# A two-layer kernel on one core: four token-block sums made by GpSimd instead of VectorE

## The chip, the cores and the metric

The kernel runs on one core of one Trainium2 chip. The metric is device time in microseconds (us), of which three runs were taken. A profile of one further execution gives the rows below. Engines are called TensorE (PE in the rows), VectorE (DVE), ScalarE (ACT), GpSimd (POOL) and SyncE (SP, which issues the DMAs).

## The reference

The input is 2048 tokens of 512 features. First layer: a 512x512 weight with a block mask, a residual and a layer norm. Second layer: a gated network with 1792 inner features whose three weights are built from a difference, then a residual and a layer norm.

```python
def _binary_diff_weight(w, base):
    d = w - base
    coeff = jnp.mean(jnp.abs(d))
    return base + coeff * jnp.sign(d)
...
W1 = _binary_diff_weight(w1, mean_w1)
W2 = _binary_diff_weight(w2, mean_w2)
W3 = _binary_diff_weight(w3, mean_w3)
gate = jnp.einsum('bsh,ih->bsi', hidden_states, W1)
up = jnp.einsum('bsh,ih->bsi', hidden_states, W3)
h = jax.nn.silu(gate) * up
return jnp.einsum('bsi,hi->bsh', h, W2)
...
x = L0_attn_data
x = _layernorm(x + _L0_attn_ref(x, L0_attn_weight, L0_attn_mask), axis=-1)
x = _layernorm(x + _L0_ffn_ref(x, L0_ffn_w1, L0_ffn_mean_w1, L0_ffn_w2, L0_ffn_mean_w2, L0_ffn_w3, L0_ffn_mean_w3), axis=-1)
```

## The kernel before, in words

All engines' programs are written out by hand, with semaphores between them; each engine runs its own list in order, so the order of the code is the order of the work. Every product is made of three TensorE products of a high and a low part: ScalarE rounds an operand to its high part (helper `copy`, line 560), and VectorE subtracts that from the operand for the low part.

The gate and up products run in 28 **blocks** k. A block is 256 inner features (a **unit** u of W1 or of W3) by 1024 tokens (a **pair** p of two groups of 512). Blocks 0 to 4 are plain: four products Q11, Q22, Q21 and Q12 into four PSUM banks. From block 5 on a block takes seven products instead of eight, from sums and differences of the four quarters of each operand (a Strassen scheme): S1 to S4 on the weight side, T1 to T4 on the token side. Its seven **parts** are written in `PARTS`; in block 5 parts 0 and 1 use banks 0 and 1, part 2 bank 2. Block 5 is the first that uses unit 3, of pair 0; block 6 is the first Strassen block of pair 1.

The token side of pair p is made once. ScalarE's `x1_parts` copies the turned tokens out of PSUM in eight fills, twice each: to the high part and, in full, to `x1_ops_raw` (semaphore `x1_kept[p]`, 8 at the end). From these come four sums, each a subtraction of 128x1024 fp32 with both operands in SBUF, in `t_part` (lines 928 to 936):

```python
if step == T_SUM3:
    dve.wait_ge(x1_kept[p], 8)
    ...
    dve.tensor_tensor(t4_hi, t2_hi, t1_lo, ALU.subtract).then_inc(done, 1)
if step == T_SUM1:
    dve.tensor_tensor(t1_lo, t1_lo, t1_hi, ALU.subtract).then_inc(done, 1)
```

SUM2 needs SUM1, SUM4 needs SUM2. Then, for T2, T1, T3 and T4 in turn, ScalarE makes the high part (`t_upper`, steps T2_HI, T1_HI, T3_HI, T4_HI) and VectorE the low part (T2_LO at line 939, T1_LO at 942, T3_LO at 945, T4_LO at 948). T2_HI waits for SUM4, T1_HI for T2_LO, T4_HI for T3_LO.

What stands around the change, in the order of each engine's list:

- VectorE, end of block 2 and block 3: SUM4 of pair 0, the last x1_lower of pair 1 (line 916, one operand in PSUM), multiply(2, Q12), T2_LO(0), two build_rows of unit 3 (line 908), T1_LO(0), T3_LO(0), T4_LO(0), the four sums of pair 1, plain_lower_rest (lines 964 and 966). Block 4: w_sums(3) (lines 977 to 989), A_LO (991), multiply(4, Q11), A_REST (995), T2_LO(1), multiply(4, Q22), T1_LO(1), multiply(4, Q21) (line 1068), and then multiply(4, Q12).
- ScalarE, block 3: T2_HI(0), sign(3), silu(3, Q11), T1_HI(0), T3_HI(0), silu(3, Q22), T4_HI(0), silu(3, Q21), plain_upper_rest, T2_HI(1). Then silu(3, Q12) and block 4: w_copy(3), on whose result w_sums(3) waits, w_hi(3), w_hi_rest(3), T1_HI(1), sign(4).
- GpSimd: after the sixteen layer-norm roots (lines 515 to 522) unit_difference(3) and (4) (line 525, 128x1024, both operands in SBUF), then the w2 pieces (line 547, 128x448) with unit_difference(5) and so on between them, each behind its load.
- TensorE: block 5 needs `multiply(4, q)` to have read bank q before it writes there (`claim_bank`), A_LO(3) ahead of part 0 and A_REST(3) ahead of part 1.
- SyncE: block 4's results go out (`store_h`) behind the multiplies, and load_unit(5) stands behind those stores.

Of the kernel before, what the change touches and what calls it, by code (L numbers as in the profile page):

```python
# [24 lines left out]
ALU = mybir.AluOpType  # L25
# [3 lines left out]
HI, LO = 0, 1  # L29
# [15 lines left out]
B11, B21, B22, T1, T2, T3, T4 = range(7)  # L45
# [35 lines left out]
T_SUM3, T_SUM1, T_SUM2, T_SUM4, T2_LO, T1_LO, T3_LO, T4_LO = range(1, 9)  # L81
# [3 lines left out]
PIECES = IC // 2  # L85
# [113 lines left out]
def build(nc, x_in, attn_w, attn_mask, w1, mean_w1, w2, mean_w2, w3, mean_w3, out):  # L199
# [6 lines left out]
    with ctx:  # L206
# [3 lines left out]
        def at(name, kb, shape, dtype):  # L210
            return nc.alloc_sbuf_tensor_at(name, shape, dtype, offset=base + kb * KB)
# [5 lines left out]
        x_raw = [at(f"x1_ops_raw_{p}", (X0_AT, X1_AT)[p], [P, 7, 2, 2, GROUP], FP32) for p in range(PAIRS)]  # L217
# [24 lines left out]
        def piece(m, k):  # L242
            if k == 0:
                return raw[:, m]
            if m == W1 and k < 5:
                return w1_pieces[:, k - 1]
            if m == W3 and k == 2:
                return w3_piece_2[:]
            return shared_pieces[:, {(W1, 5): 1, (W1, 6): 2, (W3, 1): 3, (W3, 3): 1, (W3, 4): 2, (W3, 5): 0, (W3, 6): 3}[m, k]]
# [5 lines left out]
        def w2_raw(j):  # L255
            return w2_pair(j // 2)[:, :, :, j % 2 * P:j % 2 * P + P]
# [31 lines left out]
        def sem(name):  # L288
            return ctx.enter_context(nc.semaphore(name))
# [11 lines left out]
        pool_diffed, dve_diffed, abs_summed = sem("pool_diffed"), sem("dve_diffed"), sem("abs_summed")  # L301
        sums_turned, scale_step, scale_ready = sem("sums_turned"), sem("scale_step"), sem("scale_ready")
        x1_turned, x1_hi, x1_kept, x1_lo = ([sem(f"{n}_{p}") for p in range(PAIRS)] for n in ("x1_turned", "x1_hi", "x1_kept", "x1_lo"))
        t_hi, t_step = ([sem(f"{n}_{p}") for p in range(PAIRS)] for n in ("t_hi", "t_step"))
# [187 lines left out]
        @block.gpsimd  # L492
        def _(pool):
            pool.memset(ident[:], 0.0).then_inc(consts_ready, 1)
            pool.memset(block_ones[:], 0.0).then_inc(consts_ready, 1)
            pool.memset(ones[:], 1.0).then_inc(consts_ready, 1)
            pool.memset(minus_half[:], -0.5).then_inc(consts_ready, 1)
            pool.memset(epsilon[:], EPS).then_inc(consts_ready, 1)
            pool.memset(minus_one[:], -1.0).then_inc(consts_ready, 1)
            pool.wait_ge(consts_ready, 6)  # L500
            for b in range(P // BLOCK):
                part = slice(b * BLOCK, (b + 1) * BLOCK)
                pool.memset(block_ones[part, part], 1.0).then_inc(consts_ready, 1)
            pool.wait_ge(consts_ready, 6 + P // BLOCK)
            pool.affine_select(out=ident[:], in_=ident[:], compare_op=ALU.not_equal, fill=1.0, base=0,
                               pattern=[[-1, P]], channel_multiplier=1).then_inc(consts_ready, 1)

            def root(n):

                a = n % TPG  # L510
                one = slice(a, a + 1)
                pool.wait_ge(moments_done, n + 1)
                steps = 2 * min(n, TILES) + max(n - TILES, 0)
                if n < TILES:
                    pool.tensor_tensor(minus_mean[:, one], moments[:, a, 0:1], minus_one[:], ALU.mult).then_inc(root_step, 1)
                    steps += 1
                pool.tensor_tensor(var_eps[:, one], moments[:, a, 1:2], epsilon[:], ALU.add).then_inc(root_step, 1)  # L517
                pool.wait_ge(root_step, steps + 1)
                pool.tensor_tensor(rstd[:, one], var_eps[:, one], minus_half[:], ALU.pow).then_inc(rstd_ready, 1)
                if n < TILES:  # L520
                    pool.wait_ge(rstd_ready, 2 * n + 1)
                    pool.tensor_tensor(shift[:, one], minus_mean[:, one], rstd[:, one], ALU.mult).then_inc(rstd_ready, 1)

            def subtract(part, done):
                pool.tensor_tensor(part[:, :, DIFF, :], part[:, :, DIFF, :], part[:, :, BASE, :], ALU.subtract).then_inc(done, 1)  # L525

            def subtract_piece(m, k):
                pool.wait_ge(piece_loaded[m][k], 32)
                subtract(piece(m, k), pool_diffed)

            def unit_difference(u):
                pool.wait_ge(raw_loaded[u % 2], 32 * (u // 2))
                subtract(raw[:, u % 2], raw_diffed)

            for t in range(TILES):
                if t in POOL_BEFORE_ROOT:
                    subtract_piece(*POOL_BEFORE_ROOT[t])
                root(t)
            unit_difference(3)
            unit_difference(4)  # L540
            for k in range(4, 20):
                if k % 2 == 1:
                    unit_difference((k + 5) // 2)
                c = k - 4
                part = w2_piece[:, c % W2_RING]
                pool.wait_ge(w2p_loaded[c % W2_RING], 32 * (c // W2_RING + 1))
                pool.tensor_tensor(part[:, DIFF, :], part[:, DIFF, :], part[:, BASE, :], ALU.subtract).then_inc(w2p_diffed, 1)  # L547
            unit_difference(UNITS - 1)
            for j in range(IC):
                part = w2_raw(j)  # L550
                pool.wait_ge(w2_loaded[j // 2 % 4], 32 * (j // W2_SLOTS + 1))
                pool.tensor_tensor(part[:, DIFF], part[:, DIFF], part[:, BASE], ALU.subtract).then_inc(w2_diffed, 1)  # L552
            for t in range(TILES):
                root(TILES + t)
# [281 lines left out]
        def _(dve):  # L836
# [81 lines left out]
            def t_part(p, step):  # L918
                o, r, done = x_ops[p], x_raw[p], t_step[p]
                t1_hi, t1_lo, t2_hi, t2_lo = r[:, T1, :, HI, :], r[:, T1, :, LO, :], r[:, T2, :, HI, :], r[:, T2, :, LO, :]  # L920
                t4_hi, t4_lo = r[:, T4, :, HI, :], r[:, T4, :, LO, :]
                if step == T_SUM3:
                    dve.wait_ge(x1_kept[p], 8)
                    if p == 0:
                        dve.wait_ge(abs_summed, 5)
                    else:
                        dve.wait_ge(abs_summed, 2 * PIECES)
                    dve.tensor_tensor(t4_hi, t2_hi, t1_lo, ALU.subtract).then_inc(done, 1)  # L928
                if step == T_SUM1:
                    dve.tensor_tensor(t1_lo, t1_lo, t1_hi, ALU.subtract).then_inc(done, 1)  # L930
                if step == T_SUM2:
                    dve.wait_ge(done, T_SUM1)
                    dve.tensor_tensor(t1_hi, t2_hi, t1_lo, ALU.subtract).then_inc(done, 1)
                if step == T_SUM4:
                    dve.wait_ge(done, T_SUM2)
                    dve.tensor_tensor(t4_lo, t2_lo, t1_hi, ALU.subtract).then_inc(done, 1)
                if step == T2_LO:
                    dve.wait_ge(t_hi[p], T2_HI)
                    dve.tensor_tensor(o[:, T2, :, LO, :], t1_hi, o[:, T2, :, HI, :].bitcast(FP32), ALU.subtract).then_inc(done, 1)  # L939
                if step == T1_LO:  # L940
                    dve.wait_ge(t_hi[p], T1_HI)
                    dve.tensor_tensor(o[:, T1, :, LO, :], t1_lo, o[:, T1, :, HI, :].bitcast(FP32), ALU.subtract).then_inc(done, 1)
                if step == T3_LO:
                    dve.wait_ge(t_hi[p], T3_HI)
                    dve.tensor_tensor(o[:, T3, :, LO, :], t4_hi, o[:, T3, :, HI, :].bitcast(FP32), ALU.subtract).then_inc(done, 1)  # L945
                if step == T4_LO:
                    dve.wait_ge(t_hi[p], T4_HI)
                    dve.tensor_tensor(o[:, T4, :, LO, :], t4_lo, o[:, T4, :, HI, :].bitcast(FP32), ALU.subtract).then_inc(done, 1)
# [138 lines left out]
            for k in range(BLOCKS):  # L1087
# [35 lines left out]
                if k == 3:  # L1123
                    t_part(0, T2_LO)
                    build_rows(3, 1)
                    build_rows(3, 0)
                    t_part(0, T1_LO)
                    t_part(0, T3_LO)
                    t_part(0, T4_LO)
                    t_part(1, T_SUM3)  # L1130
                    t_part(1, T_SUM1)
                    t_part(1, T_SUM2)
                    t_part(1, T_SUM4)
                    plain_lower_rest()
                if k == 4:
                    w_sums(3)
# [382 lines left out]
```

## Time and profile before

| | |
|---|---|
| median of three runs | 533.77 us (532.97 to 534.72) |
| the profiled execution | 535.36 us |
| its span in the profile | 533.4 us |
| TensorE busy | 515.4 us |
| VectorE busy | 351.2 us |
| ScalarE busy | 208.3 us |
| GpSimd busy | 118.0 us |

The rows come from the one profiled execution, and count from the start of its span. A row of a timeline gives the start, the length, the engine, the line of the kernel, the operation, output and inputs by the names of the tensors, their shapes, the number of instructions put together in it, and in brackets how long the engine sat idle before it and what ended that. In the rows the token operands of both pairs are named x_ops (with x_ops_raw for the full values), PSUM banks attn, turned and x_turned. Everything else there is in SBUF. An instruction's length includes what it waits for inside the engine, and one may start up to 0.1 us before its predecessor's end.

### The profile page before, as it was taken

The page shows a single profiled execution, that of the slowest core. Times are in us where ns is not written, and L with a number is a line of the kernel's source. Part 1 is how long each engine was busy: PE and PEld are TensorE (multiplying, and loading weights), DVE is VectorE, ACT ScalarE, POOL GpSimd, SP SyncE. Part 2 cuts the span into 40 slices and gives each one's busy share as a digit, 9 for nine tenths or more (in the row PEclk, how much of TensorE's full clock was granted, in tenths as well). Part 3 has the DMA queues.
Part 4 walks back from the last instruction along what each step waited for, and adds up shares of the span by engine and source line. Part 5 has one row for each costly group of instructions (what it writes and reads, how often), then busy time and mean ns, then how long its engine had stood idle before and what let it go on. Part 6 is the DMA issues. An engine that isn't in the chain of part 4 may idle for free.

```text
span 533.4 us, 6583 instructions
## 1 busy us (share of the span) xinstructions
PE 515.4 (97%) x2396; PEld 425.7 (80%) x2396; DVE 351.2 (66%) x541; ACT 208.3 (39%) x360; POOL 118.0 (22%) x156
## 2 busy tenths in 40 slices
PE   3999999999989999999999999999999999999995
PEld 3788888888768888888888788887788888888884
DVE  5468874588988677777677687877956554435121
ACT  2268777454352343352352343426353060420000
POOL 1374240301042330330320340214000211212001
PEclk9999999999999999999999999999999999999999
DMA  8996972442644354345333553474755490740101
GB/s 310 387 386 220 339 258 72 178 122 80 194 155 148 133 172 164 118 173 168 113 138 112 198 165 105 131 231 165 256 152 223 133 340 21 250 164 20 39 21 39
DMA packets 52671, 90.61 MB, mean 170 GB/s; under 512 B 4512, under 2 KB 15776, under 8 KB 52640
## 3 DMA queue, kind: packets, MB, share of 16 engines
q1 hardware_dynamic: 52640, 90.20, 49.2%
q8 instruction: 19, 0.31, 0.2%
q14 instruction: 12, 0.10, 0.1%
HBM read 67.11 MB, written 23.07 MB: 169 GB/s over the span
## 4 chain that ended last, share of the span: by engine, by line
PE 85%; DVE 9%; issue 3%; ACT 2%; DMA 1%; SPq 0%; POOLq 0%; DVEq 0%; POOL 0%; ACTq 0%
PE attn L1252 58%; PE x_turned L1252 21%; PE turned L1246 3%; PE x_turned L1246 2%; DVE h L1068 1%; DMA attn_mask<-L_attn_mask 1%; ACT x_ops L560 0%; DVE x_ops L939 0%; DVE x_ops L945 0%; DVE w_raw L1073 0%; DVE x_ops_raw L928 0%; DVE w_raw L908 0%; ACT h L711 0%; DVE w_split L1078 0%; DVE w_ops_raw L977 0%
## 5 line engine op out<-in xcount | busy, mean ns | idle before, releaser
L1252 PE MATMUL attn<-x_ops,w_ops 128*128 128x512 f32 x810 | 198.6, 392 | 2.4 <-DVE sums L1037 1.3
L1252 PEld LDWEIGHTS attn<-x_ops,w_ops 128*128 128x128 f32 x810 | 150.3, 188 | 34.7 <-DVE sums L1037 1.8
L1252 PE MATMUL attn<-w_split,h_split 128*128 128x512 f32 x504 | 117.6, 390 | 0.0
L1252 PEld LDWEIGHTS attn<-w_split,h_split 128*128 128x128 f32 x504 | 94.2, 188 | 19.4
L1252 PE MATMUL x_turned<-x_ops,w_ops 128*128 128x512 f32 x336 | 85.2, 391 | 0.3 <-DVE h L1049 0.3
L1252 PEld LDWEIGHTS x_turned<-x_ops,w_ops 128*128 128x128 f32 x336 | 62.6, 188 | 13.9 <-DVE h L1049 0.8
L525 POOL TENSOR_TENSOR w_raw<-w_raw 128x1024 f32<-128x1024 f32 x12 | 29.3, 2443 | 169.3 <-DMA w_raw<-L_ffn_mean_w 169.3
L560 ACT ACTIVATE h_split<-h_split_raw 128x512 fp32r<-128x512 f32 x56 | 33.4, 628 | 50.5 <-DMA h_split_raw<-h_scratch 49.6
L560 ACT ACTIVATE sums<-attn 128x512 f32<-128x512 f32 x23 | 13.5, 587 | 75.4 <-PE attn L1252 75.4
L1252 PE MATMUL x_turned<-w_split,h_split 128*128 128x512 f32 x168 | 40.8, 390 | 0.6 <-DVE sums L1057 0.6
L517 POOL TENSOR_TENSOR var_eps<-moments,epsilon 128x1 f32<-128x1 f32 x32 | 8.6, 269 | 146.4 <-DVE moments L882 146.4
L1084 DVE TENSOR_TENSOR h_split<-h_split_raw,h_split 128x512 fp32r<-128x512 f32 x56 | 35.4, 682 | 5.4 <-ACT h_split L560 5.3
L1252 PE MATMUL attn<-attn_weight_split,x_split 128*128 128x512 f32 x144 | 38.1, 416 | 0.6 <-DVE x_split L875 0.6
L1209 DVE TENSOR_TENSOR y<-y,attn 128x512 f32<-128x512 f32 x12 | 8.2, 687 | 45.6 <-PE attn L1252 45.6
L1252 PEld LDWEIGHTS x_turned<-w_split,h_split 128*128 128x128 f32 x168 | 31.5, 188 | 7.5 <-DVE sums L1057 1.0
L1252 PEld LDWEIGHTS attn<-attn_weight_split,x_split 128*128 128x128 f32 x144 | 27.6, 199 | 6.6 <-DVE x_split L875 1.0
L711 ACT ACTIVATE h<-h 128x512 f32<-128x512 f32 x33 | 20.7, 628 | 29.4 <-DVE h L1049 17.0
L1068 DVE TENSOR_TENSOR h<-h,sums 128x512 f32<-128x512 f32 x36 | 28.0, 777 | 4.0 <-DVE sums L1057 0.5
L552 POOL TENSOR_TENSOR w_raw<-w_raw 128x512 f32<-128x512 f32 x14 | 19.7, 1427 | 47.9 <-DMA w_raw<-L_ffn_mean_w 47.9
L908 DVE SCALAR_TENSOR_TENSOR w_raw<-w_raw,scale 128x512 f32<-128x512 f32 x28 | 24.7, 895 | 4.0 <-ACT w_raw L599 4.0
L547 POOL TENSOR_TENSOR w_pieces<-w_pieces 128x448 f32<-128x448 f32 x16 | 22.6, 1433 | 15.9 <-DMA w_pieces<-L_ffn_mean_w 15.9
L560 ACT ACTIVATE w_ops<-w_ops_raw 128x1280 fp32r<-128x1280 f32 (+2 forms) x13 | 15.2, 1176 | 17.9 <-DVE w_ops_raw L989 17.9
(139 smaller groups left out, 599.1 us busy)
## 6 DMA issues: line engine op xcount, KB each, us to landing
h_scratch<-h SPq DMA_DIRECT2D x56, 256.0 KB, 2.5
h_split_raw<-h_scratch SPq DMA_DIRECT2D x56, 256.0 KB, 6.0
w_raw<-L_ffn_w SPq DMA_DIRECT2D x21, 512.0 KB, 4.8
w_raw<-L_ffn_mean_w SPq DMA_DIRECT2D x21, 512.0 KB, 5.5
x<-L_attn_data SPq DMA_DIRECT2D x16, 256.0 KB, 6.4
x_scratch<-x_rows SPq DMA_DIRECT2D x16, 256.0 KB, 5.3
y<-x_scratch SPq DMA_DIRECT2D x16, 256.0 KB, 7.1
out<-y SPq DMA_DIRECT2D x16, 256.0 KB, 2.0
```

What stands on the lines that cost most here:

```text
L517: pool.tensor_tensor(var_eps[:, one], moments[:, a, 1:2], epsilon[:], ALU.add).then_inc(root_step, 1)
L525: pool.tensor_tensor(part[:, :, DIFF, :], part[:, :, DIFF, :], part[:, :, BASE, :], ALU.subtract).then_inc(done, 1)
L547: pool.tensor_tensor(part[:, DIFF, :], part[:, DIFF, :], part[:, BASE, :], ALU.subtract).then_inc(w2p_diffed, 1)
L552: pool.tensor_tensor(part[:, DIFF], part[:, DIFF], part[:, BASE], ALU.subtract).then_inc(w2_diffed, 1)
L560: act.activation(dst, src, ACT.Copy).then_inc(done, 1)
L711: act.activation(h[:, to, :], src, ACT.Silu).then_inc(silu_done, 1)
L908: dve.scalar_tensor_tensor(out=part[:, DIFF, :], in0=part[:, DIFF, :], scalar=scale[:, m:m + 1], in1=part[:, BASE, :], op0=ALU.mult, op1=A ...
L1068: dve.tensor_tensor(to, to, src, ALU.mult).then_inc(h_done, 1)
L1084: dve.tensor_tensor(h_split[b % 2][:, s, LO, :], h_raw[b % 2][:, s, LO, :], h_split[b % 2][:, s, HI, :].bitcast(FP32), ALU.subtract).then_ ...
L1209: dve.tensor_tensor(y[:, t % 8, :], y[:, t % 8, :], out_banks[a][:], ALU.add).then_inc(added, 1)
L1246: last = pe.transpose(dst[:, n * P:(n + 1) * P], src, ident[:])
L1252: done = pe.matmul(dst, lhs(l), rhs(r), start=first and n == 0, stop=last and n == 2, skip_group_check=onto_read)
```

## The change

The four sums of pair 1 leave VectorE's list in block 3 and go to GpSimd's list, between unit_difference(3) and unit_difference(4). Each now waits for the one before. The sums of pair 0 stay on VectorE, as do all T_LO steps. The wait for `x1_kept[1]` and for the last piece of the weight sums (`abs_summed`) moves along.

```diff
@@ GpSimd
             unit_difference(3)
+            def t_sum(step):
+                r, done = x_raw[1], t_step[1]
...
+                if step == T_SUM3:
+                    pool.wait_ge(x1_kept[1], 8)
+                    pool.wait_ge(abs_summed, 2 * PIECES)
+                    pool.tensor_tensor(t4_hi, t2_hi, t1_lo, ALU.subtract).then_inc(done, 1)
+                if step == T_SUM1:
+                    pool.wait_ge(done, T_SUM3)
+                    pool.tensor_tensor(t1_lo, t1_lo, t1_hi, ALU.subtract).then_inc(done, 1)
+                if step == T_SUM2:
+                    pool.wait_ge(done, T_SUM1)
+                    pool.tensor_tensor(t1_hi, t2_hi, t1_lo, ALU.subtract).then_inc(done, 1)
+                if step == T_SUM4:
+                    pool.wait_ge(done, T_SUM2)
+                    pool.tensor_tensor(t4_lo, t2_lo, t1_hi, ALU.subtract).then_inc(done, 1)
+            t_sum(T_SUM3)
+            t_sum(T_SUM1)
+            t_sum(T_SUM2)
+            t_sum(T_SUM4)
             unit_difference(4)
@@ VectorE, block 3
                     t_part(0, T4_LO)
-                    t_part(1, T_SUM3)
-                    t_part(1, T_SUM1)
-                    t_part(1, T_SUM2)
-                    t_part(1, T_SUM4)
                     plain_lower_rest()
```

GpSimd's list before, from the last root on: unit_difference(3) and (4), then w2 pieces with later unit differences between them. The words in brackets are the semaphores that a row waits for.

```order
L522 TENSOR_TENSOR shift<-minus_mean,rstd 128x1 [waits rstd_ready]
L525 TENSOR_TENSOR w_raw<-w_raw 128x2x512 [waits raw_loaded_1]
L525 TENSOR_TENSOR w_raw<-w_raw 128x2x512 [waits raw_loaded_0]
L547 TENSOR_TENSOR w_pieces<-w_pieces 128x448 [waits w2p_loaded_0]
L525 TENSOR_TENSOR w_raw<-w_raw 128x2x512 [waits raw_loaded_1]
L547 TENSOR_TENSOR w_pieces<-w_pieces 128x448 [waits w2p_loaded_1]
```

The same place in the changed kernel (x_ops_raw_52 holds the full values of pair 1):

```order
L522 TENSOR_TENSOR shift<-minus_mean,rstd 128x1 [waits rstd_ready]
L525 TENSOR_TENSOR w_raw<-w_raw 128x2x512 [waits raw_loaded_1]
L549 TENSOR_TENSOR x_ops_raw_52<-x_ops_raw_52 128x2x512 [waits abs_summed,x1_kept_1]
L552 TENSOR_TENSOR x_ops_raw_52<-x_ops_raw_52 128x2x512 [waits t_step_1]
L555 TENSOR_TENSOR x_ops_raw_52<-x_ops_raw_52 128x2x512 [waits t_step_1]
L558 TENSOR_TENSOR x_ops_raw_52<-x_ops_raw_52 128x2x512 [waits t_step_1]
L525 TENSOR_TENSOR w_raw<-w_raw 128x2x512 [waits raw_loaded_0]
L571 TENSOR_TENSOR w_pieces<-w_pieces 128x448 [waits w2p_loaded_0]
```

Four rows have come in ahead of the second unit difference, each with a wait, and everything behind them stands four rows later.

VectorE's list before, in block 3 (x_ops_49 and x_ops_raw_51 belong to pair 0):

```order
L939 TENSOR_TENSOR x_ops_49<-x_ops_raw_51,x_ops_49 128x2x512 [waits t_hi_0]
L908 SCALAR_TENSOR_TENSOR w_raw<-w_raw,scale 128x512 [waits signed] x2
L942 TENSOR_TENSOR x_ops_49<-x_ops_raw_51,x_ops_49 128x2x512 [waits t_hi_0]
L945 TENSOR_TENSOR x_ops_49<-x_ops_raw_51,x_ops_49 128x2x512 [waits t_hi_0]
L948 TENSOR_TENSOR x_ops_49<-x_ops_raw_51,x_ops_49 128x2x512 [waits t_hi_0]
L928 TENSOR_TENSOR x_ops_raw_52<-x_ops_raw_52 128x2x512 [waits abs_summed,x1_kept_1]
L930 TENSOR_TENSOR x_ops_raw_52<-x_ops_raw_52 128x2x512
L933 TENSOR_TENSOR x_ops_raw_52<-x_ops_raw_52 128x2x512 [waits t_step_1]
L936 TENSOR_TENSOR x_ops_raw_52<-x_ops_raw_52 128x2x512 [waits t_step_1]
L964 TENSOR_TENSOR w_ops<-w_ops_raw,w_ops 128x256 [waits rest_hi]
L966 TENSOR_TENSOR w_ops<-w_ops_raw,w_ops 128x3x256 [waits rest_hi]
```

And in the changed kernel, where the same lines have other numbers:

```order
L961 TENSOR_TENSOR x_ops_49<-x_ops_raw_51,x_ops_49 128x2x512 [waits t_hi_0]
L932 SCALAR_TENSOR_TENSOR w_raw<-w_raw,scale 128x512 [waits signed] x2
L964 TENSOR_TENSOR x_ops_49<-x_ops_raw_51,x_ops_49 128x2x512 [waits t_hi_0]
L967 TENSOR_TENSOR x_ops_49<-x_ops_raw_51,x_ops_49 128x2x512 [waits t_hi_0]
L970 TENSOR_TENSOR x_ops_49<-x_ops_raw_51,x_ops_49 128x2x512 [waits t_hi_0]
L986 TENSOR_TENSOR w_ops<-w_ops_raw,w_ops 128x256 [waits rest_hi]
L988 TENSOR_TENSOR w_ops<-w_ops_raw,w_ops 128x3x256 [waits rest_hi]
```

The four rows of pair 1 are gone, and plain_lower_rest follows T4_LO directly.

## Rows read from the trace of the kernel before

**Rows 1.** The page: busy time, share of the span and instructions.
```profile
PE 515.4 (97%) x2396; PEld 425.7 (80%) x2396; DVE 351.2 (66%) x541; ACT 208.3 (39%) x360; POOL 118.0 (22%) x156
```

**Rows 2.** Stretches: length, busy (count) by engine, granted clock, DMA share, GB/s.
```profile
core 0: us, PE busy (x) PEld busy (x) DVE busy (x) ACT busy (x) POOL busy (x), PEclk, DMA share, GB/s
127.50:138.20 10.70, 10.03 (x45) 7.85 (x44) 8.98 (x14) 6.69 (x9) 0.00 (x0) 1.00 0.13 49
...
150.00:170.00 20.00, 18.32 (x84) 14.57 (x83) 16.75 (x23) 6.97 (x13) 6.58 (x4) 1.00 0.45 153
```

**Rows 3.** TensorE's timeline at the start of block 5.
```profile
134.60 2.92 PE L1252 MATMUL attn<-x_ops,w_ops 128*128 128x512 f32 x12
138.19 2.11 PE L1252 MATMUL attn<-x_ops,w_ops 128*128 128x512 f32 x8 [0.67 <-DVE h L1068]
```

**Rows 4.** The chain of waits in order of time: start, length, engine, tensor, line.
```profile
121.54 2.18 DVE x_ops_raw L928
...
126.15 1.24 DVE x_ops_raw L936
...
131.25 1.28 ACT w_ops L560
...
135.22 1.07 ACT x_ops L560
```

**Rows 5.** VectorE's timeline in blocks 3 and 4.
```profile
114.46 1.22 DVE L939 TENSOR_TENSOR x_ops<-x_ops_raw,x_ops 128x1024 fp32r<-128x1024 f32 x1
115.59 1.41 DVE L908 SCALAR_TENSOR_TENSOR w_raw<-w_raw,scale 128x512 f32<-128x512 f32 x2
116.92 1.22 DVE L942 TENSOR_TENSOR x_ops<-x_ops_raw,x_ops 128x1024 fp32r<-128x1024 f32 x1
...
120.40 1.23 DVE L948 TENSOR_TENSOR x_ops<-x_ops_raw,x_ops 128x1024 fp32r<-128x1024 f32 x1 [1.13 <-ACT x_ops L560]
...
127.63 0.95 DVE L966 TENSOR_TENSOR w_ops<-w_ops_raw,w_ops 128x768 fp32r<-128x768 f32 x1
129.47 0.43 DVE L977 TENSOR_TENSOR w_ops_raw<-w_ops_raw 128x256 f32<-128x256 f32 x1 [0.90 <-ACT w_ops_raw L560]
...
137.46 0.68 DVE L1068 TENSOR_TENSOR h<-h,attn 128x512 f32<-128x512 f32 x1
```

**Rows 6.** ScalarE's timeline in the same blocks.
```profile
112.56 0.59 ACT L560 ACTIVATE x_ops_raw<-turned 128x512 f32<-128x512 f32 x1
...
119.31 1.06 ACT L560 ACTIVATE x_ops<-x_ops_raw 128x1024 fp32r<-128x1024 f32 x1 [1.10 <-DVE x_ops L945]
...
120.77 1.14 ACT L560 ACTIVATE w_ops<-w_ops_raw 128x256 fp32r<-128x256 f32 x2
127.41 1.06 ACT L560 ACTIVATE x_ops<-x_ops_raw 128x1024 fp32r<-128x1024 f32 x1 [5.49 <-DVE x_ops_raw L936]
...
128.85 0.59 ACT L560 ACTIVATE w_ops_raw<-turned 128x512 f32<-128x512 f32 x1
```

**Rows 7.** Timeline of VectorE and GpSimd at two places where they meet.
```profile
43.21 2.39 POOL L525 TENSOR_TENSOR shared_pieces<-shared_pieces 128x1024 f32<-128x1024 f32 x1
...
43.75 2.94 DVE L887 TENSOR_TENSOR shared_pieces<-shared_pieces 128x1024 f32<-128x1024 f32 x1
...
144.45 1.22 DVE L948 TENSOR_TENSOR x_ops<-x_ops_raw,x_ops 128x1024 fp32r<-128x1024 f32 x1
...
145.39 2.54 POOL L525 TENSOR_TENSOR w_raw<-w_raw 128x1024 f32<-128x1024 f32 x1 [22.75 <-DMA w_raw<-L_ffn_mean_w]
145.58 0.68 DVE L1053 TENSOR_TENSOR sums<-sums,attn 128x512 f32<-128x512 f32 x1
146.37 2.10 DVE L1068 TENSOR_TENSOR h<-h,sums 128x512 f32<-128x512 f32 x1
```

**Rows 8.** GpSimd's timeline: a root's steps, and the first w2 piece.
```profile
22.50 0.19 POOL L517 TENSOR_TENSOR var_eps<-moments,epsilon 128x1 f32<-128x1 f32 x1
22.77 0.55 POOL L519 TENSOR_TENSOR rstd<-var_eps,minus_half 128x1 f32<-128x1 f32 x1
...
120.39 2.25 POOL L547 TENSOR_TENSOR w_pieces<-w_pieces 128x448 f32<-128x448 f32 x1 [15.86 <-DMA w_pieces<-L_ffn_mean_w]
```

More of the change, by code:

```diff
@@ L539, in _ @@
             unit_difference(3)
+            def t_sum(step):
+                r, done = x_raw[1], t_step[1]
+                t1_hi, t1_lo, t2_hi, t2_lo = r[:, T1, :, HI, :], r[:, T1, :, LO, :], r[:, T2, :, HI, :], r[:, T2, :, LO, :]
+                t4_hi, t4_lo = r[:, T4, :, HI, :], r[:, T4, :, LO, :]
+                if step == T_SUM3:
[15 more added lines that the diff above has]
+            t_sum(T_SUM4)
             unit_difference(4)
@@ L923, in t_part @@
                     dve.wait_ge(x1_kept[p], 8)
[L924 to L927, printed above, removed]
+                    dve.wait_ge(abs_summed, 5)
                     dve.tensor_tensor(t4_hi, t2_hi, t1_lo, ALU.subtract).then_inc(done, 1)
```

## The prediction

> **What bounds the kernel now.** I read the busy shares on the profile's page first: TensorE is busy for 97% of the span [rows 1]. A change to VectorE or GpSimd can therefore win only what TensorE waits, and anything that makes TensorE wait more is paid in full, because nothing behind it has slack to give it back. Next the table by stretches: around the changed code, from 127.5 to 138.2, TensorE is busy 10.03 of 10.70 us, so 0.67 us is idle; from 150 to 170 it is busy 18.32 of 20.00, so 1.68 us is idle [rows 2]. In both the granted clock is 1.00, the 2.4 GHz level, so the clock plays no part. TensorE's timeline shows the 0.67 us as one gap: parts 0 and 1 of block 5 start at 134.60 and end at 137.52, and part 2 starts at 138.19, released by VectorE's L1068 [rows 3]. That is claim_bank(5, 2): bank 2 comes free when multiply(4, Q21) has read it. So the question is when VectorE reaches multiply(4, Q21), which ran from 137.46 to 138.14 [rows 5].
>
> The chain of waits says why it was that late: it runs through the four sums on VectorE, 121.54 to 127.39, then ScalarE's w_hi_rest at 131.25 and T1_HI at 135.22 [rows 4]. Of the steps between, the timelines show that SUM4's end released T2_HI on ScalarE at 127.41; silu(3, Q12) and w_copy(3) stand behind it in that queue, w_copy(3) ended at 129.44, and w_sums(3) on VectorE started at 129.47 [rows 5, 6]. Everything from w_sums(3) to multiply(4, Q21) is a fixed sequence of VectorE and ScalarE steps of 8.7 us that the change does not touch. So the end moves as the start of w_sums(3) moves.
>
> **What the change removes.** Four subtractions of 128x1024 leave VectorE's queue: 5.85 us by the chain, of which the first took 2.18 [rows 4] because GpSimd's first w2 piece ran at 120.39 [rows 8]. If that were all, w_copy(3) would next wait for TensorE's turn of unit 3 instead, and multiply(4, Q21) would come before 137.52. Then the gap of 0.67 us goes and nothing else does. This is the most the change can win here: 0.13% of the run. The timed spread cannot tell a change of less than about 0.3%, 1.6 us, from none.
>
> **What it adds, and what the two engines do to each other.** GpSimd gets four subtractions of the same shape as unit_difference, 2.39 us alone [rows 7], each behind a wait on the one before. They may start when the last x1_kept is signalled, at 112.56 + 0.59 = 113.15 [rows 6]; VectorE works from 114.46 on T2_LO, two build_rows, T1_LO, T3_LO and T4_LO of pair 0, all of which read two SBUF operands [rows 5]. So the price hangs on what happens when GpSimd and such a VectorE instruction meet. The trace of before shows it:
> - At 43.21 GpSimd subtracts for 2.39 us, to 45.60. VectorE's L887, which takes 1.22 alone, starts at 43.75 and takes 2.94, to 46.69: 1.09 us behind GpSimd's end [rows 7]. It did not run at all beside it.
> - At 145.39 GpSimd's 2.54 us ends at 147.93; VectorE's L1068 with both operands in SBUF starts at 146.37 and ends at 148.47, 0.54 us behind that end, while L1053, with one operand in PSUM, takes its usual 0.68 beside the same GpSimd instruction [rows 7].
> - The other way round: VectorE's L948 ended at 145.67, and GpSimd's subtraction that met it ended 2.26 us later [rows 7].
> - Who is next: at 120.39 GpSimd waits for L948 (1.23, undisturbed, to 121.63) and ends at 122.64; VectorE's next instruction, which started at 121.54, had to wait for it [rows 5, 8] and took 2.18 [rows 4]. So the one that has waited gets in between two VectorE instructions of a full queue.
>
> I therefore take it as one after the other, in turn: a GpSimd subtraction ends 2.26 us after the VectorE instruction ahead of it, a T step 1.09 after GpSimd's, a build_rows 0.55 (as L1068, the same 512 columns). In us:
> - SUM3 starts with the release, 113.25, and ends at 115.64. T2_LO waits and ends at 116.73 (before: 115.68).
> - SUM1 118.99, build_rows 119.54, SUM2 121.80, build_rows 122.35, SUM4 124.61, T1_LO 125.70.
> - unit_difference(4), now behind the sums on GpSimd: 127.96. T3_LO: 129.05. The first w2 piece, 448 columns and about 1.0: 130.06, beside ScalarE's T4_HI, so it costs nothing.
> - ScalarE's T4_HI then starts at 129.08, where it started at 119.31 before, released by T3_LO [rows 6]: 9.8 us later.
>
> T4_HI stands ahead of the whole rest of ScalarE's queue. From its start to the end of plain_upper_rest it took 2.60 us (119.31 to 121.91), and from T2_HI's start to w_copy's end 2.03 (127.41 to 129.44) [rows 6]. SUM4 is done by then, so T2_HI(1) follows at once, 0.1 us before the other's end as in a full queue: 129.08 + 2.60 - 0.10 + 2.03 = 133.61. VectorE's T4_LO and plain_lower_rest (the last of it 0.95 [rows 5]) fit in before that. Against 129.44 this is **4.2 us later**, and by the fixed sequence behind it multiply(4, Q21) and part 2 of block 5 are 4.2 us later. Waits of TensorE that come earlier (block 4's bank 2 needs silu(3, Q21), which is behind T4_HI; block 5's first parts need A_LO and A_REST of unit 3) lie inside this and are not added.
>
> **What else moves.** unit_difference(4) ends some 23 us later, but sign(4) reads it only after T1_HI(1), past 135 [rows 4], and is 4.2 us later itself: nothing. On SP nothing is reordered; store_h of block 4 waits for the multiplies, and load_unit(5) behind it, so GpSimd's next work, and the 1.68 us that TensorE lost after 150, shift along. I give no gain there.
>
> The rule in the Trainium skill that speaks against this change is in SBUF — State Buffer, section "Who interferes with whom": a VectorE instruction with two SBUF inputs and a GpSimd instruction that reads SBUF take the same port pair for a whole instruction, and order of issue decides who blocks. The trace agrees (2.94 us for 1.22). On the one point that the rows leave open, whether SUM2 gets in between the two build_rows, issue order gives SUM2, and with it the sum of 4.2 us and not the 3.0 of the first rival.
>
> **The rivals.**
> 1. The two build_rows pass together. GpSimd's next instruction after a wait on its own step starts 0.08 us behind the last (22.50 + 0.19 to 22.77) [rows 8], and the second build_rows would come some 0.45 after the release, so SUM2 should be first; how soon after its start it claims is not shown. If it loses: build_rows 120.21, SUM2 122.47, T1_LO 123.56, SUM4 125.82, T3_LO 126.91, T4_LO after unit_difference(4) 130.26, w2 piece 131.27, plain_lower_rest 132.5 on VectorE. w_sums(3) then 3.0 us late: 536.8.
> 2. VectorE's full queue goes through and GpSimd waits. Only T2_LO is late, by 1.05; T3_LO ends near 120.3, SUM1, SUM2 and SUM4 follow with T4_LO between them, 128.3 for SUM4; T2_HI is 0.9 late: 534.7. Against it stands the row at 120.39.
> 3. The other side, not slower: the two do not hold each other up, VectorE's six instructions keep their lengths, and only the 0.67 us is seen: 533.1. The point at which it turns: T4_HI may start as late as 129.44 - 4.53 = 124.9, 5.6 us later than before, for an unchanged time; the freed queue pays for that much. My sum has 9.8. For it speaks only that GpSimd sat idle for 15.86 us ahead of 120.39 [rows 8], with nothing of its own to be late; against it all of rows 7.
>
> Bounds of the sum: were each GpSimd instruction to need its full 2.39 after a wait (four times 0.13) and each VectorE one its full 1.22 or 0.75 (three times 0.13, twice 0.2), it would be 5.5 us. The lower end is rival 1, 3.0.
>
> **How the numbers follow.** The profiled execution is 535.36 us with a span of 533.40, 1.96 around it; the sum makes the span 537.6. It was 1.6 above the median of the timed runs, 533.77, to which I add the same 4.2: 538.0. Chances: the forecast with its bound to 5.5, 0.60; rival 1, 0.15; rival 2, 0.10; rival 3, 0.07; more than 5.5, 0.05; a gain of over 1.6 us, which needs the stalls after 150 to go too, 0.03. So slower 0.80, same 0.17, faster 0.03. The range takes the forecast, rival 1 and the spread of runs (0.9 us): 535.8 to 539.8.
>
> **What would show it.** On VectorE in block 3: T2_LO, both build_rows, T1_LO and T3_LO each over 2 us in place of 0.7 to 1.2, with GpSimd's sums between them; T4_HI near 129; w_sums(3) near 133.6; a gap of TensorE of 2 to 3 us ahead of part 2 of block 5, ended by L1068's successor. If the five VectorE instructions keep their lengths, rival 3 holds; if only T2_LO is long, rival 2. The forecast is wrong in size if the build_rows come as a pair, and wrong in kind if T4_HI starts before 124.9.

## The result and the profile after

Four runs of the kernel after took 538.51 to 542.27 us, median 540.95; four of the kernel before, 532.97 to 534.98, median 534.25. The ratio is 1.0114, 95% interval 1.0081 to 1.0148: slower, as forecast, but 2.95 us above the forecast of 538.0 and outside the range of 535.8 to 539.8. The profiled execution took 541.66, its span 539.7. Lines of the changed kernel have moved down by 22 to 24: ScalarE's copy helper 560 is now 584, VectorE's 908, 939 and 1068 are 932, 961 and 1090.

The page's busy shares of the kernel after answer to [rows 1]:

```profile
PE 517.2 (96%) x2396; PEld 425.5 (79%) x2396; DVE 357.4 (66%) x537; ACT 208.1 (39%) x360; POOL 129.0 (24%) x160
```

VectorE lost four instructions (541 to 537), and its busy time still rose from 351.2 to 357.4 us. The table by stretches of the kernel after, with the columns of [rows 2] and its first stretch moved by 4.2:

```profile
131.70:142.40 10.70, 8.79 (x36) 6.31 (x35) 8.93 (x13) 6.69 (x10) 0.00 (x0) 1.00 0.13 49
150.00:170.00 20.00, 18.33 (x84) 14.62 (x83) 17.49 (x22) 7.63 (x14) 11.32 (x6) 1.00 0.43 142
```

In the first, TensorE is idle for 1.91 us where it was idle for 0.67. After 150 it is idle for 1.67 where it was 1.68: nothing was given back there. The granted clock is 1.00 in both.

GpSimd's timeline of the kernel after: the four sums (L549 to L558), unit_difference(4) (L525) and the first w2 piece (L571). Columns: start, length, engine, line, operation, output<-input, shape, count, and in brackets the idle time before it and what ended that.

```profile
114.06 2.41 POOL L549 TENSOR_TENSOR x_ops_raw<-x_ops_raw 128x1024 f32<-128x1024 f32 x1 [13.13 <-ACT x_ops_raw L584]
116.55 3.28 POOL L552 TENSOR_TENSOR x_ops_raw<-x_ops_raw 128x1024 f32<-128x1024 f32 x1
119.92 2.73 POOL L555 TENSOR_TENSOR x_ops_raw<-x_ops_raw 128x1024 f32<-128x1024 f32 x1
122.72 2.73 POOL L558 TENSOR_TENSOR x_ops_raw<-x_ops_raw 128x1024 f32<-128x1024 f32 x1
125.40 3.38 POOL L525 TENSOR_TENSOR w_raw<-w_raw 128x1024 f32<-128x1024 f32 x1
128.74 2.12 POOL L571 TENSOR_TENSOR w_pieces<-w_pieces 128x448 f32<-128x448 f32 x1
```

VectorE's timeline in the same blocks answers to [rows 5]:

```profile
115.29 2.27 DVE L961 TENSOR_TENSOR x_ops<-x_ops_raw,x_ops 128x1024 fp32r<-128x1024 f32 x1
117.48 5.70 DVE L932 SCALAR_TENSOR_TENSOR w_raw<-w_raw,scale 128x512 f32<-128x512 f32 x2
123.11 3.42 DVE L964 TENSOR_TENSOR x_ops<-x_ops_raw,x_ops 128x1024 fp32r<-128x1024 f32 x1
126.45 3.41 DVE L967 TENSOR_TENSOR x_ops<-x_ops_raw,x_ops 128x1024 fp32r<-128x1024 f32 x1
130.98 1.23 DVE L970 TENSOR_TENSOR x_ops<-x_ops_raw,x_ops 128x1024 fp32r<-128x1024 f32 x1 [1.12 <-ACT x_ops L584]
...
134.43 0.43 DVE L999 TENSOR_TENSOR w_ops_raw<-w_ops_raw 128x256 f32<-128x256 f32 x1 [0.96 <-ACT w_ops_raw L584]
...
142.40 0.68 DVE L1090 TENSOR_TENSOR h<-h,attn 128x512 f32<-128x512 f32 x1
```

T2_LO, the two build_rows, T1_LO and T3_LO add up to 14.80 us; before they added up to 5.07 (1.22, 1.41, 1.22 and, for T3_LO, 1.22 again). T4_LO at 130.98, behind the last GpSimd instruction of the group, has its old length. ScalarE's timeline answers to [rows 6]: T4_HI waits 9.81 us, T2_HI(1) follows without the 5.49 it waited before, and w_copy(3) is the last row.

```profile
129.89 1.06 ACT L584 ACTIVATE x_ops<-x_ops_raw 128x1024 fp32r<-128x1024 f32 x1 [9.81 <-DVE x_ops L967]
...
132.38 1.04 ACT L584 ACTIVATE x_ops<-x_ops_raw 128x1024 fp32r<-128x1024 f32 x1
...
133.80 0.60 ACT L584 ACTIVATE w_ops_raw<-turned 128x512 f32<-128x512 f32 x1
```

TensorE's timeline from block 4's bank 2 to block 5's part 2 answers to [rows 3]:

```profile
131.49 1.65 PE L1270 MATMUL attn<-x_ops,plain_a 128*128 128x512 f32 x6 [1.33 <-ACT h L735]
...
137.41 1.65 PE L1270 MATMUL attn<-x_ops,w_ops 128*128 128x512 f32 x6 [0.19 <-DVE h L1090]
140.78 1.67 PE L1270 MATMUL attn<-x_ops,w_ops 128*128 128x512 f32 x6 [1.72 <-DVE h L1090]
143.13 3.01 PE L1270 MATMUL attn<-x_ops,w_ops 128*128 128x512 f32 x12 [0.68 <-DVE h L1090]
```

The wait ahead of part 2 is what it was, 0.68 for 0.67. The loss lies in three waits before it, 1.33 + 0.19 + 1.72 = 3.24 us, and in what comes on top of each when TensorE starts again: six products after a wait take 1.65 to 1.67 us, six without one 1.52 to 1.54, and without a wait a row starts some 0.15 before the end of the one ahead of it. That makes about 0.3 for each wait, together some 0.9. The waits end with silu(3, Q21) at 131.44, multiply(4, Q11) at 137.36 and multiply(4, Q22) at 140.73.

The chain of waits (start, length, engine, tensor, line) answers to [rows 4]. It no longer runs through VectorE's sums, but stays on TensorE up to 130.17:

```profile
127.39 2.78 PE attn L1270 x12
130.17 0.01 ACTq L682
130.18 0.68 issue
130.86 0.58 ACT h L735
131.43 1.04 ACT w_ops L584 x2
```

It passes from ScalarE to TensorE at 130.17, at w_copy(3)'s wait (line 682) for TensorE to be done with the slot, and calls the 0.68 us up to silu(3, Q21), at 130.86, "issue". By ScalarE's timeline that engine was at work on T4_HI then, from 129.89 to 130.95. T4_HI and the sums on GpSimd are not in this part of the chain: read alone it hides the cause here, and the timelines of the engines show it.

**Where the 6.3 us of the profiled execution came from.** The start of the same matmul in both traces gives TensorE's delay along the kernel: 0.15 us early at first, +0.98 between 78 and 88 us, **+4.11 from block 3 to part 2 of block 5** (0.83 before, 4.94 behind it), then +0.69 around 343 and +0.66 around 365. Two thirds lie where the change is, a third at three places that it does not touch. The experiments ask whether that third belongs to the change.

### The profile page after: what moved, and what is told of

Read it like the earlier page. It is cut to its first block, busy times and chain, and to the rows that moved or that the text cites. A ratio compares the mean times of both kernels' runs of the same rounds, so it can differ in the third digit from the quotient of the medians.

```text
span 539.7 us, 6583 instructions
## 1 busy us (share of the span) xinstructions
PE 517.2 (96%) x2396; PEld 425.5 (79%) x2396; DVE 357.4 (66%) x537; ACT 208.1 (39%) x360; POOL 129.0 (24%) x160
## 4 chain that ended last, share of the span: by engine, by line
PE 83%; DVE 8%; ACT 3%; issue 3%; POOL 1%; DMA 1%; SPq 0%; POOLq 0%; DVEq 0%; ACTq 0%
PE attn L1270 56%; PE x_turned L1270 20%; PE turned L1264 3%; PE x_turned L1264 2%; DVE h L1090 1%; DMA attn_mask<-L_attn_mask 1%; DVE w_raw L1095 1%; DVE w_raw L932 1%; ACT w_ops L584 0%; ACT x_ops L584 0%; POOL shift L522 0%; ACT h L735 0%; DVE h L1075 0%; DVE stats L902 0%; DVE w_split L1100 0%
## 5 line engine op out<-in xcount | busy, mean ns | idle before, releaser
L525 POOL TENSOR_TENSOR w_raw<-w_raw 128x1024 f32<-128x1024 f32 x12 | 30.0, 2504 | 164.4 <-DMA w_raw<-L_ffn_mean_w 164.4
L932 DVE SCALAR_TENSOR_TENSOR w_raw<-w_raw,scale 128x512 f32<-128x512 f32 x28 | 30.1, 1087 | 4.8 <-ACT w_raw L623 4.6
L571 POOL TENSOR_TENSOR w_pieces<-w_pieces 128x448 f32<-128x448 f32 x16 | 22.4, 1417 | 0.0
```

What stands on the lines that cost most here:

```text
L932: dve.scalar_tensor_tensor(out=part[:, DIFF, :], in0=part[:, DIFF, :], scalar=scale[:, m:m + 1], in1=part[:, BASE, :], op0=ALU.mult, op1=A ...
```

## The experiments

The runs were taken on two chips, each with runs of the kernel before among them: repeat, null, ud4_first and one_sum on one (31 runs of before, median 534.6), the other four on the other (29 runs, median 534.28). A ratio with its interval is estimated from the single runs, and is not the quotient of the two medians. The theory: VectorE and GpSimd instructions with two SBUF operands take strict turns, and the price is that alternation up to T4_HI. Its rivals: the waits themselves cost; or the sums are merely slow on GpSimd. For the third outside the change: it follows from the change, or it is scatter. "Local" is the delay of TensorE, against the first profile of before, that is added from T2_LO to part 2 of block 5; for the kernel after it was +4.11.

**repeat** runs the kernel after again, unedited.

> The changed kernel once more, unaltered. Theory of chance meetings: in every execution the chain from T2_LO to part 2 of block 5 is 4.1 us longer (fixed turns of GpSimd and VectorE), and what the first profile lost beyond that (about 1.0 us at 79 us, 1.3 us at 343 to 365 us) comes from other meetings of the two engines, whose winner hangs on tenths of a microsecond; so the profile of this run shows the 4.1 us again, the three other places show other amounts, and the ratio is nearer 1.008 to 1.010. Rival, a second fixed cost: the 1.3 us at 343 to 365 come back in full and the ratio stays at 1.011 to 1.013.

Measured: 539.06 us (8 runs, 537.6 to 541.15), ratio 1.0073 (1.0046 to 1.0100). Local +4.11. Of the rest, TensorE is 2.62 us early by 21 us (more on that at the end), has +0.92 at 78 to 88 again, and +1.0 at 343 and 365 together, where the first profile of after had +1.35.

**null** runs the kernel before beside itself; the whole change is undone.

> The kernel before against itself: ratio 1.000 within 0.003. Theory of chance meetings: its profile differs from the first profile of before by up to 1 us at the same three places (79, 343, 365 us) and nowhere in blocks 3 to 5. Rival, a second fixed cost of the change: the three places look as in the first profile of before.

Measured: 534.38 us (12 runs, 532.85 to 536.94), ratio 0.9992 (0.9972 to 1.0013). Local -0.22. Without the change it is late where the kernel after was late far from the change: +0.95 at 78 to 88, +0.30 at 343 and +0.89 at 365. At the first place GpSimd and VectorE meet. First the kernel before, GpSimd's and VectorE's timeline there (L522 and L515 are two layer-norm roots' steps, L892 a unit difference):

```profile
74.42 0.19 POOL L522 TENSOR_TENSOR shift<-minus_mean,rstd 128x1 f32<-128x1 f32 x1
74.55 1.23 DVE L892 TENSOR_TENSOR w_raw<-w_raw 128x1024 f32<-128x1024 f32 x1 [0.20 <-DMA w_raw<-L_ffn_mean_w]
74.56 1.27 POOL L515 TENSOR_TENSOR minus_mean<-moments,minus_one 128x1 f32<-128x1 f32 x1
```

And null:

```profile
73.94 1.22 DVE L892 TENSOR_TENSOR w_raw<-w_raw 128x1024 f32<-128x1024 f32 x1
74.09 1.12 POOL L522 TENSOR_TENSOR shift<-minus_mean,rstd 128x1 f32<-128x1 f32 x1
```

In the first, the unit difference was released by a load 0.13 us after the earlier root's last step had begun, and held up the next root; in null it came 0.15 us sooner than that step, which took 1.12 for 0.19. In the kernel after the same step took 1.15, and the chain of waits of that kernel runs through it, on over ScalarE and the build_rows, to TensorE at 79.15. So some 0.9 us of TensorE hang on which comes first, in kernels with the change and without.

**ud4_first**: unit_difference(4) goes ahead of the sums again, where it has time.

```diff
+            unit_difference(4)
             t_sum(T_SUM3)
...
             t_sum(T_SUM4)
-            unit_difference(4)
```

> The changed kernel with unit_difference(4) ahead of the four sums on GpSimd, as early as it was before. Theory of turns: T3_LO no longer waits for it but for the first w2 piece (about 1.0 instead of 2.3 us), T4_HI starts 1.2 us earlier than in the changed kernel, and part 2 of block 5 is 2.9 us later than before instead of 4.1: 1.2 us less than the changed kernel. Rival (the sums' own length and not the turns set the end): no difference from the changed kernel.

Measured: 537.39 us (12 runs, 536.5 to 538.83), ratio 1.0044 (1.0026 to 1.0061). Local +2.85. Timelines of VectorE and ScalarE:

```profile
112.86 2.27 DVE L961 TENSOR_TENSOR x_ops<-x_ops_raw,x_ops 128x1024 fp32r<-128x1024 f32 x1
...
123.99 2.15 DVE L967 TENSOR_TENSOR x_ops<-x_ops_raw,x_ops 128x1024 fp32r<-128x1024 f32 x1
...
126.18 1.06 ACT L584 ACTIVATE x_ops<-x_ops_raw 128x1024 fp32r<-128x1024 f32 x1 [8.53 <-DVE x_ops L967]
```

T3_LO now meets the short w2 piece (448 columns) instead of a subtraction of 1024, and takes 2.15 for 3.41. From the start of T2_LO to T4_HI it is 13.32 us where the kernel after has 14.60: 1.28 less, and TensorE loses 4.11 - 2.85 = 1.26 less. The length of the alternation is the price.

**one_sum**: only SUM3 stays on GpSimd, behind unit_difference(4); the other three go back to VectorE.

```diff
+            unit_difference(4)
             t_sum(T_SUM3)
-            t_sum(T_SUM1)
-            t_sum(T_SUM2)
-            t_sum(T_SUM4)
-            unit_difference(4)
...
                 if step == T_SUM1:
+                    if p == 1:
+                        dve.wait_ge(done, T_SUM3)
...
                     t_part(0, T4_LO)
+                    t_part(1, T_SUM1)
+                    t_part(1, T_SUM2)
+                    t_part(1, T_SUM4)
```

> Only SUM3 goes to GpSimd, behind unit_difference(4); SUM1, SUM2 and SUM4 stay on VectorE. Theory of turns: only T2_LO meets it (1.0 us longer), T4_HI is 1.0 us later than before, SUM4 ends about 1 us earlier than before, the gap of 0.67 us ahead of part 2 of block 5 goes or shrinks: 0.3 to 0.7 us faster than before, ratio 0.9987 to 0.9995. Rival (any of the four sums on GpSimd costs its share, about 1 us each): 1 us slower, ratio 1.002.

Measured: 535.87 us (12 runs, 532.6 to 536.63), ratio 0.9995 (0.9973 to 1.0017). Local -0.89. On VectorE's timeline only the instruction that meets the sum is long:

```profile
112.12 2.27 DVE L960 TENSOR_TENSOR x_ops<-x_ops_raw,x_ops 128x1024 fp32r<-128x1024 f32 x1
114.31 1.40 DVE L929 SCALAR_TENSOR_TENSOR w_raw<-w_raw,scale 128x512 f32<-128x512 f32 x2
115.63 1.21 DVE L963 TENSOR_TENSOR x_ops<-x_ops_raw,x_ops 128x1024 fp32r<-128x1024 f32 x1
```

The gap of 0.67 us of [rows 3] is gone, with the start after it. That is about the most that a freed VectorE can give here. The times cannot tell it from no change: seven of the twelve runs lie above 535.8 and five below 534.7, and the runs of before spread as wide.

**repeat2** runs the kernel after a third time, on the second chip.

> The changed kernel unaltered, a third time. Theory of chance meetings (the fixed cost is 4.1 us, all else is scatter): ratio between 1.006 and 1.010, and the profile has 4.1 us between TensorE's block 2 and part 2 of block 5 again. Rival (the first result's 1.0114 is the level and the repeat was low by chance): ratio 1.011 or above.

Measured: 538.27 us (10 runs, 536.88 to 541.95), ratio 1.0078 (1.0052 to 1.0103). Local +4.11. Nothing is added at 78 to 88, where the first profile of after had +0.98; at 343 it has +0.79 and at 365 -0.71, which makes +0.1 for +1.35. With null, late without the change, this shows that 78 to 88 and 365 do not belong to the change. At 343 the three executions of the kernel after have +0.69, +0.47 and +0.79, and null only +0.30; one_sum and one_sum_piece, which lose nothing in blocks 3 to 5, have +0.75 and +0.04. So it scatters there in every kernel, and some tenths for the change are not excluded.

**write_only**: as ud4_first, but each of the four subtractions on GpSimd is a fill of the same 128x1024 output, with the same waits and signals. It reads nothing, so the kernel leaves out the sums of pair 1.

```diff
-                    pool.tensor_tensor(t4_hi, t2_hi, t1_lo, ALU.subtract).then_inc(done, 1)
+                    pool.memset(t4_hi, 0.5).then_inc(done, 1)
...
```

> unit_difference(4) is ahead and the four sums on GpSimd are replaced by four memsets of the same four outputs, with the same waits: pair 1's sums are left out, and GpSimd writes 128x1024 each time without reading. Theory that the two engines hold each other up only where both read SBUF: T2_LO, both build_rows, T1_LO and T3_LO keep 1.2 and 0.7 us, T4_HI is on time, the gap ahead of part 2 of block 5 is gone: as before or 0.7 us faster, ratio 0.998 to 1.000. Rival (any GpSimd instruction on the same tensors, or the wait itself, delays VectorE): these five are longer by the memsets' length, about 1 us each.

Measured: 534.37 us (10 runs, 532.77 to 537.18), ratio 0.9991 (0.9966 to 1.0016). Local -0.87. Timelines of GpSimd and VectorE, and at the end the first w2 piece and T4_LO:

```profile
112.22 0.96 POOL L552 MEMSET x_ops_raw<- 128x1024 f32 x1
...
112.45 1.22 DVE L961 TENSOR_TENSOR x_ops<-x_ops_raw,x_ops 128x1024 fp32r<-128x1024 f32 x1
...
113.24 0.95 POOL L555 MEMSET x_ops_raw<- 128x1024 f32 x1
...
113.59 1.41 DVE L932 SCALAR_TENSOR_TENSOR w_raw<-w_raw,scale 128x512 f32<-128x512 f32 x2
...
117.60 1.15 POOL L571 TENSOR_TENSOR w_pieces<-w_pieces 128x448 f32<-128x448 f32 x1 [2.39 <-DMA w_pieces<-L_ffn_mean_w]
...
118.40 1.44 DVE L970 TENSOR_TENSOR x_ops<-x_ops_raw,x_ops 128x1024 fp32r<-128x1024 f32 x1 [1.13 <-ACT x_ops L584]
```

The waits and signals of the change cost nothing. The fills are also shorter than the subtractions (0.96 for 2.4), so the time alone does not separate "no reads" from "short"; the rows do. The fill at 112.22 has 0.73 us beside T2_LO, and the next lies wholly beside T2_LO and build_rows, and all keep their lengths, while beside a subtraction each was lengthened. The same run has an instruction that reads and is hardly longer than a fill: the w2 piece, 1.15 us, ends at 118.75, and T4_LO, which meets it, takes 1.44 for 1.22 and ends 1.09 us behind it, as a T step behind a long subtraction does. So it is not their length that spares VectorE beside the fills; what is left is that they read nothing. By the Trainium skill, SBUF — State Buffer, section "Who interferes with whom", a VectorE instruction with two SBUF inputs contends with a GpSimd instruction that reads SBUF, not with one that only writes there; these rows agree.

**late_sums**: the kernel after, with the sums held back until T3_LO is done.

```diff
                     pool.wait_ge(x1_kept[1], 8)
+                    pool.wait_ge(t_step[0], T3_LO)
```

> The changed kernel, but GpSimd's four sums also wait until T3_LO of pair 0 is done, so that the chain up to T4_HI is undisturbed. Theory of turns, with GpSimd's own length: T4_HI is on time near 119, but the sums start 6 us later and meet T4_LO and plain_lower_rest, SUM4 ends near 130.6, T2_HI and with it w_sums(3) are 3.2 to 3.6 us late: ratio 1.006 to 1.007. Rival (the only harm is T4_HI in front of ScalarE's queue): as before, ratio 1.000.

Measured: 538.53 us (6 runs, 537.4 to 540.36), ratio 1.0070 (1.0043 to 1.0097). Local +3.49. T4_HI is on time, at 119.20, and most of the loss is still there. Timelines of GpSimd and ScalarE:

```profile
119.31 2.41 POOL L550 TENSOR_TENSOR x_ops_raw<-x_ops_raw 128x1024 f32<-128x1024 f32 x1 [19.15 <-issue]
121.80 3.25 POOL L553 TENSOR_TENSOR x_ops_raw<-x_ops_raw 128x1024 f32<-128x1024 f32 x1
125.13 2.45 POOL L556 TENSOR_TENSOR x_ops_raw<-x_ops_raw 128x1024 f32<-128x1024 f32 x1
127.66 2.99 POOL L559 TENSOR_TENSOR x_ops_raw<-x_ops_raw 128x1024 f32<-128x1024 f32 x1
...
130.68 1.06 ACT L585 ACTIVATE x_ops<-x_ops_raw 128x1024 fp32r<-128x1024 f32 x1 [8.88 <-POOL x_ops_raw L559]
```

Now the sums meet T4_LO and plain_lower_rest, end at 130.65, and T2_HI(1) waits for them. Alone they would take 9.8 us, an estimate (four times 2.39 and three times 0.08), and end at 129.1, still 1.7 us behind the 127.39 at which VectorE was done with them [rows 4]. So with this late start the rival "merely slow" is about half of the loss. In the kernel after it is none of it: started at 114.06, the sums would end at 123.9 alone, and even with the turns SUM4 ended at 125.45, 4.4 us ahead of T4_HI. Holding the four sums back only exchanges one cost for the other.

**one_sum_piece**: one_sum, and one w2 piece that met the first w_sums step ahead of block 6 goes behind the next unit difference.

```diff
-                c = k - 4
+                for c in {6: (), 7: (2, 3)}.get(k, (k - 4,)):
```

> Only SUM3 on GpSimd, and in addition the w2 piece 2 on GpSimd behind unit_difference(6), not ahead of it. Theory of turns: piece 2 no longer meets w_sums of block 5 (L977 0.43 instead of 1.37 us), TensorE's wait of 1.3 us in block 6 shrinks by about 0.9 us, nothing waits for piece 2 later: with the 0.7 us of SUM3 alone 1.3 to 1.7 us faster than before, ratio 0.997. Rival (VectorE is behind there anyway, and the piece costs the same where it goes): as SUM3 alone, ratio 0.9995.

Measured: 532.83 us (12 runs, 530.17 to 534.26), ratio 0.9955 (0.9933 to 0.9978): 2.4 us (1.2 to 3.6) faster than the kernel before, and faster than the kernel after. Up to part 2 of block 5 TensorE gains 0.89, as in one_sum, and a further 0.95 in block 6. Timelines of VectorE and TensorE:

```profile
146.15 0.41 DVE L998 TENSOR_TENSOR w_ops_raw<-w_ops_raw 128x256 f32<-128x256 f32 x1
...
149.72 1.66 PE L1272 MATMUL attn<-x_ops,w_ops 128*128 128x512 f32 x6 [0.32 <-DVE sums L1058]
```

The first w_sums step takes 0.41 where it took 1.37, in before and in one_sum, and TensorE waits 0.32 in block 6 where it waited 1.34 and 1.29. From T2_LO to block 6 TensorE gains 1.97 us in all, more than was expected and within the interval.

## Why the prediction was right or wrong

**The bound and the direction** held. TensorE's 4.11 us of delay at part 2 of block 5 are not made up for anywhere behind it.

**Strict turns** held in order and in length. SUM3 was released 0.83 us later than the profile of before would have it, because the last x1_kept was (113.39 for 112.56); that comes from the place at 78 to 88 us. With 0.83 added, SUM3, SUM1, SUM2, SUM4 and unit_difference(4) were forecast to end at 116.47, 119.82, 122.63, 125.44 and 128.79; by GpSimd's rows they ended at 116.47, 119.83, 122.65, 125.45 and 128.78. T4_HI was due at 129.91 and started at 129.89. w_sums(3) started at 134.43 for 129.47, 4.96 late; less 0.83 that is 4.13, for the forecast 4.2.

**Rival 1**, the build_rows as a pair, is out: SUM2 ended at 122.65, between them, and the pair ended at 123.18, as forecast by turns. **Rival 2** is out: all five instructions are long, not T2_LO alone. **Rival 3** is out for the same reason, though its turning point of 124.9 for T4_HI fits: in ud4_first T4_HI came at 126.18 with TensorE 1.62 us early, so 2.90 past that point, and 2.85 were lost. late_sums shows that an early T4_HI is needed and not enough: there the end of SUM4 was the one that came last.

**The shape of the gap** was forecast only in part. A gap of 2 to 3 us was to show ahead of part 2; that one kept its 0.68, and the time went in three waits ahead of it. The prediction had named such waits as lying inside the 4.2, and still expected a large part of it in the one gap. The end is the same either way, because the forecast moved the whole sequence behind w_sums(3).

**Nothing after 150** held for the block behind the change: 1.67 us idle for 1.68, and TensorE's delay stays between 4.91 and 4.95 from 150 to 300 us.

**The step that failed is the range's term "the spread of runs (0.9 us)", and with it the base, 533.77.** Both came from three runs. The 31 and 29 runs of before have medians of 534.6 and 534.28 and lie between 531.74 and 538.35, so single executions spread over 6.6 us. From the base of the first comparison, 534.25, the same 4.2 gives 538.45; the other 2.5 us of the median of 540.95 did not come back in eighteen further runs of the same kernel, whose medians are 539.06 and 538.27, and whose ratios of 1.0073 and 1.0078 are +3.9 and +4.2 us. Three of the first four runs lay above 540, and five of the eighteen later ones: as far as these runs tell, the first four had drawn the upper end. The range's upper end, 539.8, is also lower than the prediction's own terms make it: 533.77 with the bound of 5.5 and 0.9 of spread is 540.2, still below 540.95. What had lengthened the first profile of after at 78 to 88 and at 365 us, 1.64 us of the 6.3, is in null too and missing in repeat2. What stays open: the three intervals have 1.0081 to 1.0100 in common, 4.3 to 5.3 us, so some tenths of a microsecond beside the 4.1 are not excluded; of the places seen, only the one at 343 us could hold them. Nor was the first comparison's median itself taken apart run by run, as only one of its four executions has a trace.

## What to carry to other kernels

A subtraction moved to an idle GpSimd is not free for VectorE: while both queues are full of instructions with two SBUF operands, they take turns, so count the alternation up to the next result that another engine waits for. Move only what the next steps have room for, as SUM3 here: it made T4_HI 1.06 us late, and T2_HI behind it still waited 3.42 us. And look for short VectorE steps on the path that meet a GpSimd instruction which could as well run a little later. Take the spread from many runs, and compare several profiles before a delay far from the change is put down to it.

## What the runs showed that was not expected

Some 2 us of this kernel's time are decided in the first 21 us. The first twelve products of 128x512 take 5.02 to 5.12 us in the first profiles of before and after, in null and in late_sums, and 3.02 to 3.04 in the other six. TensorE's timeline of before, then of repeat:

```profile
16.29 5.03 PE L1252 MATMUL attn<-attn_weight_split,x_split 128*128 128x512 f32 x12 [0.56 <-DVE x_split L875]
```
```profile
15.67 3.02 PE L1270 MATMUL attn<-attn_weight_split,x_split 128*128 128x512 f32 x12 [0.84 <-DVE x_split L899]
```

That is 0.42 us for a product against 0.25. The eight transposes just before have two speeds as well: 1.9 us in the four slow starts, 1.04 in ud4_first and one_sum_piece, 1.6 to 1.9 in the other four. So TensorE works at about half its later pace until a point that lies ahead of those transposes in two executions, among or just behind them in four, and at the end of the twelve products in four. The granted clock reads 1.00, the 2.4 GHz level, from 14 to 22 us in all ten, so the rows do not show the lower level there, though half the pace would fit 1.2 GHz; what moves the point no run showed.

The four profiled executions with the slow start took 0.7 to 2.6 us more than the median of their kernel, and of the six others five took less than theirs and one 0.2 more. So the start is likely a large part of the spread over single runs; runs without a trace cannot be placed.

Even GpSimd's smallest step, of 128x1, is held up to the end of a VectorE instruction with two SBUF operands: 1.12 and 1.15 us for 0.19, in null and in the kernel after.
